# Bidirectional mixing with an expert-tile FFN: the floor of the denominator moved into the product with the reciprocal's seed

## What was changed

1. DVE no longer writes the floored denominator. `max(den, floor)` is the first half of one DVE operation whose second half multiplies by the seed; it replaces the DVE floor (one for one) and POOL's den*seed product. It stands at the end of the group, after the division of r.
2. ACT makes the seed from the unfloored sum, in two operations where there was one: relu(bits(den) - bits(floor)), then seed_top - that.
3. ACT's next own exp follows the seed and waits for DVE's new product.
4. POOL adds beta (16 x) in place of DVE.
5. For batches 0 to 2 POOL adds the upper half of the selected row to the lower half, and DVE reduces 128x1024 elements in place of 128x2048.
6. Two small tables are made at the start (three DVE operations on 32 columns).

```diff
 # ACT
-    a.wait_ge(s["denominator_floored"], k)
+    a.wait_ge(s["denominator_seeded"], k)
     a.activation(own_ps, kbuf[:, shares[k] % 2, :], ACT.Exp, bias=ul[:, l, m:m + 1])
 def seed(k):
-    a.wait_ge(s["denominator_floored"], k + 1)
-    a.activation(F[:, i, 0, :].bitcast(i32), G[:, i, 0, :].bitcast(i32), ACT.Copy, scale=-1.0, bias=SEED)
+    a.wait_ge(s["denominator_summed"], k + 1)
+    a.activation(F[:, i, 0, :], own_ps.bitcast(i32), ACT.Relu, bias=below[:, l, m, b:b + 1])
+    a.wait_ge(s["seed_ready"], 2 * k + 1)
+    a.activation(F[:, i, 0, :].bitcast(i32), F[:, i, 0, :], ACT.Identity, scale=-1.0,
+                 bias=seed_top[:, l, m, b:b + 1])
 # slots and mix: seed(k - 1) now stands before own_exp(k)
 # POOL, seeded(k)
-    g.wait_ge(s["seed_ready"], k + 1)
-    g.tensor_tensor(EU[:, i, :], G[:, i, 0, :], F[:, i, 0, :], ALU.mult).then_inc(s["denominator_seeded"], 1)
+    g.wait_ge(s["seed_ready"], 2 * k + 2)
 # POOL, rows(t)
     g.tensor_tensor(xf[:, c1, :], xf[:, c1, :], gam[:, :], ALU.mult).then_inc(s["gamma_applied"], 1)
+    g.wait_ge(s["gamma_applied"], t)
+    g.tensor_tensor(xf[:, c1, :], xf[:, c1, :], bet[:, :], ALU.add).then_inc(s["beta_applied"], 1)
 # POOL, select_slice
+    if n == TC:
+        g.wait_ge(s["slice_selected"], b + 1)
+        g.tensor_tensor(xf[:, :, 0:C // 2], xf[:, :, 0:C // 2], xf[:, :, C // 2:C], ALU.add).then_inc(s["halves_added"], 1)
 # DVE
-def floor_under(k):
-    nc.vector.tensor_scalar(G[:, i, 0, :], own_ps, floor[:, l, m, b:b + 1], None, ALU.max).then_inc(s["denominator_floored"], 1)
+def seeded_denominator(k):
+    v.wait_ge(s["denominator_summed"], k + 1)
+    v.wait_ge(s["seed_ready"], 2 * k + 2)
+    nc.vector.scalar_tensor_tensor(EU[:, i, :], own_ps, floor[:, l, m, b:b + 1], F[:, i, 0, :],
+                                   ALU.max, ALU.mult).then_inc(s["denominator_seeded"], 1)
 # DVE, weigh_and_divide (and the same order in rows)
     add_own(w)
     first_factor(r)
-    floor_under(w)
     second_factor(r)
     gate_input(r)
+    seeded_denominator(w)
 # DVE, rows(t)
-    v.wait_ge(s["gamma_applied"], t - 1)
-    nc.vector.tensor_tensor(xf[:, c2, :], xf[:, c2, :], bet[:, :], ALU.add).then_inc(s["beta_applied"], 1)
 # DVE, gather(b)
-    v.wait_ge(s["slice_selected"], b + 1)
-    nc.vector.tensor_reduce(xb, xf[:, :, :].rearrange("p c (t j) -> p c j t", j=SLICE), axis=AX, op=ALU.add)
+    v.wait_ge(s["slice_selected"] if lo < TC else s["halves_added"], b + 1)
+    nc.vector.tensor_reduce(xb, xf[:, :, 0:C if lo < TC else C // 2].rearrange("p c (t j) -> p c j t", j=SLICE), axis=AX, op=ALU.add)
```

More of the change, by code:

```diff
@@ L132, in build_program @@
         floor = sb("floor", [P, 2, CT, B], f32)
+        below = sb("below", [P, 2, CT, B], f32)
+        seed_top = sb("seed_top", [P, 2, CT, B], f32)
         wl = sb("wl", [P, 2, CT], f32)
@@ L195, in build_program @@
                  "own_exp_scaled edge_set forward_scanned backward_scanned own_value_ready "
-                 "denominator_summed denominator_floored numerator_summed seed_ready denominator_seeded "
+                 "denominator_summed floors_made numerator_summed seed_ready denominator_seeded "
                  "numerator_seeded factor_squared first_factor_applied quotient_ready gate_tanh_ready "
@@ L202, in build_program @@
                  "beta_applied signs_ready signs_matched tile_scores_ready chain_step range_step "
-                 "tile_chosen slice_selected slice_ready ranges_updated chosen_turned chosen_copied "
+                 "tile_chosen slice_selected halves_added slice_ready ranges_updated chosen_turned chosen_copied "
                  "tables_looked_up tables_copied ranges_turned ranges_reduced range_looked_up offset_ready "
@@ L555, in seed @@
                 i = k % 2
-                a.wait_ge(s["denominator_floored"], k + 1)
-                a.activation(F[:, i, 0, :].bitcast(i32), G[:, i, 0, :].bitcast(i32), ACT.Copy, scale=-1.0, bias=SEED).then_inc(s["seed_ready"], 1)
+                b, m, l = steps[k]
+                a.wait_ge(s["denominator_summed"], k + 1)
+                a.activation(F[:, i, 0, :], own_ps.bitcast(i32), ACT.Relu, bias=below[:, l, m, b:b + 1]).then_inc(s["seed_ready"], 1)
+                a.wait_ge(s["seed_ready"], 2 * k + 1)
+                a.activation(F[:, i, 0, :].bitcast(i32), F[:, i, 0, :], ACT.Identity, scale=-1.0,
+                             bias=seed_top[:, l, m, b:b + 1]).then_inc(s["seed_ready"], 1)
             def squares(k):
@@ L562, in squares @@
                 a.wait_ge(s["numerator_seeded"], k + 1)
+                a.wait_ge(s["denominator_seeded"], k + 1)
                 if k >= 1 and steps[k - 1][2] == 0:
@@ L579, in slot @@
                     exponentials(shares[k])
-                own_exp(k)
                 if k >= 1:
                     seed(k - 1)
+                own_exp(k)
                 if steps[k][2] == 0:
@@ L593, in _ @@
             a.wait_ge(s["mixing_scales_ready"], 3)
+            a.wait_ge(s["floors_made"], 2)
             slot(0)
@@ L602, in _ @@
                 squares(k - 2)
+                seed(k - 1)
                 own_exp(k)
-                seed(k - 1)
                 if steps[k][2] == 0:
@@ L684, in mix @@
                         exponentials(shares[scan])
-                    own_exp(scan)
                 if weigh is not None and i < PAIRS:
                     seed(weigh)
+                if scan is not None:
+                    own_exp(scan)
                 if weigh is not None and steps[weigh][2] == 0:
@@ L1029, in _ @@
             v.wait_ge(s["mixing_scales_ready"], 3)
+            low = below[:, :, :, :].rearrange("p l m b -> p (l m b)")
+            link(nc.vector.tensor_copy(low, flat[3].bitcast(i32)))
+            nc.vector.tensor_scalar(seed_top[:, :, :, :].rearrange("p l m b -> p (l m b)"), low, -1.0, SEED, ALU.mult, ALU.add).then_inc(s["floors_made"], 1)
+            nc.vector.tensor_scalar(low, low, -1.0, None, ALU.mult).then_inc(s["floors_made"], 1)
+            v.wait_ge(s["mixing_scales_ready"], 3)
             slot(0)
@@ L1056, in rows @@
                 scan, w, r = mixes
-                if third:
-                    v.wait_ge(s["gamma_applied"], t - 1)
-                    nc.vector.tensor_tensor(xf[:, c2, :], xf[:, c2, :], bet[:, :], ALU.add).then_inc(s["beta_applied"], 1)
                 if start:
@@ L1118, in gather @@
                                                  .broadcast_to([P, (TC - lo) * TILES, SLICE]), ALU.mult))
-                v.wait_ge(s["slice_selected"], b + 1)
-                nc.vector.tensor_reduce(xb, xf[:, :, :].rearrange("p c (t j) -> p c j t", j=SLICE),
+                v.wait_ge(s["slice_selected"] if lo < TC else s["halves_added"], b + 1)
+                nc.vector.tensor_reduce(xb, xf[:, :, 0:C if lo < TC else C // 2].rearrange("p c (t j) -> p c j t", j=SLICE),
                                         axis=AX, op=ALU.add).then_inc(s["slice_ready"], 1)
```

## The computation

```python
# per channel, scan over T in both directions
a = a * decay + exp(min(k, 30)) * v          # nf, nb
b = b * decay + exp(min(k, 30))              # df, db
euk = exp(min(u + k, 30))
num = nf + nb - ekv + euk * v
den = df + db - ek + euk
out = sigmoid(r) * (num / max(den, 1e-8)) * (0.8 + 0.2 * tf)
# layer 0: FP4-quantised gate/up, silu(gate) * up, down, RMS norm, residual
# layer 1: layer norm (gamma, beta); the signs of xn choose one of 64 tiles of 8 dims per token;
x_slice = take_along_axis(xn, tok_dims)      # the 8 dims of the chosen tile
# then a 16-knot spline on x_slice, whose range is the min and max over all tokens of the tile; residual
```

## Baseline

| | before |
|---|---|
| median of 3 (us) | 632.58 (631.15 to 633.32) |
| profiled execution: time / span (us) | 631.02 / 629.3 |
| PE, DVE, ACT, POOL busy (us) | 402.3, 505.9, 308.8, 345.0 |
| share of the chain that ended last | DVE 47%, PE 26%, issue 15%, ACT 5%, POOL 3% |

### Profiler output for the unedited kernel

How to read it: one execution, slowest core, us unless ns; L and a number is a source line. 1 busy time by engine, 2 the same in 40 slices (tenths; PEclk the granted TensorE clock), 3 DMA queues, 4 the chain that set the end, 5 groups by cost and what they waited for, 6 DMA issues and landing times.

```text
span 629.3 us, 5734 instructions
## 1 busy us (share of the span) xinstructions
PE 402.3 (64%) x1731; PEld 175.9 (28%) x1731; DVE 505.9 (80%) x737; ACT 308.8 (49%) x590; POOL 345.0 (55%) x280
## 2 busy tenths in 40 slices
PE   0000055756968696787888967878889999994200
PEld 0000012322423243333333423333334445441100
DVE  3799999998999886996988859969888685125886
ACT  2663554446734664355546743445467433346104
POOL 2658688667766662643656626436556431245237
PEclk9999998877978988887889978878899999998555
DMA  7400001100005010000000100000002100000004
GB/s 261 167 17 17 17 34 28 57 17 0 18 1 218 17 67 1 18 1 17 17 1 17 68 1 17 1 17 1 1 0 74 67 0 1 1 33 1 0 1 103
DMA packets 12783, 21.88 MB, mean 35 GB/s; under 512 B 2960, under 2 KB 3152, under 8 KB 12752
## 3 DMA queue, kind: packets, MB, share of 16 engines
q1 hardware_dynamic: 11312, 21.48, 9.6%
q0 software_dynamic: 1440, 0.04, 0.7%
HBM read 17.28 MB, written 4.24 MB: 34 GB/s over the span
## 4 chain that ended last, share of the span: by engine, by line
DVE 47%; PE 26%; issue 15%; ACT 5%; POOL 3%; DMA 2%; SPq 1%; POOLq 0%; DVEq 0%; ACTq 0%
DVE F L930 11%; DVE G L937 9%; PE ps L760 6%; PE ps L761 6%; PE ps L762 6%; DVE ps L954 3%; DVE F L946 3%; PE ps L847 2%; PE ps L848 2%; PE ps L849 2%; POOL out L509 2%; DVE Tg L1173 2%; DVE xs L1120 2%; DMA xTb<-in_xT 2%; DVE ps L982 2%
## 5 line engine op out<-in xcount | busy, mean ns | idle before, releaser
L760 PE MATMUL ps<-base_hi,wg_hi 128*128 128x512 f16 x352 | 148.0, 420 | 96.6 <-DVE Tg L1173 74.5
L761 PE MATMUL ps<-base_lo,wg_hi 128*128 128x512 f16 x352 | 146.8, 417 | 0.0
L762 PE MATMUL ps<-base_hi,wg_lo 128*128 128x512 f16 x352 | 145.9, 415 | 0.0
L488 POOL TENSOR_TENSOR h_lo<-Tg,h_hi 128x512 f16<-128x512 f32 x44 | 52.6, 1196 | 139.8 <-ACT h_hi L713 139.6
L760 PEld LDWEIGHTS ps<-base_hi,wg_hi 128*128 128x128 f16 x352 | 37.0, 105 | 154.1 <-DVE Tg L1173 84.0
L937 DVE TENSOR_TENSOR_SCAN G<-ps,F 128x512 f32<-128x512 f32 x64 | 78.9, 1274 | 1.1
L847 PE MATMUL ps<-wd_hi,h_hi 128*128 128x512 f16 x176 | 68.7, 390 | 14.7 <-DVE xf L1082 12.6
L713 ACT ACTIVATE h_hi<-Tg 128x512 f16<-128x512 f32 x44 | 27.6, 628 | 87.4 <-DVE Tg L1177 87.4
L848 PE MATMUL ps<-wd_lo,h_hi 128*128 128x512 bf16 x176 | 68.6, 390 | 0.0
L849 PE MATMUL ps<-wd_hi,h_lo 128*128 128x512 f16 x176 | 68.3, 388 | 0.0
L762 PEld LDWEIGHTS ps<-base_hi,wg_lo 128*128 128x128 bf16 x352 | 37.3, 106 | 50.8 <-issue 16.3
(11 more groups left out here) (165 smaller groups left out, 840.2 us busy)
## 6 DMA issues: line engine op xcount, KB each, us to landing
kbuf<-in_kT SPq DMA_DIRECT2D x20, 256.0 KB, 3.0
xTb<-in_xT SPq DMA_DIRECT2D x4, 1024.0 KB, 6.0
z<-in_x SPq DMA_DIRECT2D x4, 1024.0 KB, 9.5
out<-z SPq DMA_DIRECT2D x16, 256.0 KB, 2.7
h_lo<-in_gu_pack SPq DMA_DIRECT2D x1, 704.0 KB, 6.6
xf<-in_gu_scale SPq DMA_DIRECT2D x1, 704.0 KB, 7.8
z<-in_dn_pack SPq DMA_DIRECT2D x1, 640.0 KB, 11.9
h_hi<-in_dn_scale SPq DMA_DIRECT2D x1, 640.0 KB, 12.7
```

Of the source, the lines that this page charges most:

```text
L488: g.tensor_tensor(h_lo[:, j, :], Tg[:, j % 2, :], h_hi[:, j, :], ALU.subtract).then_inc(s["hidden_low"], 1)
L760: nc.tensor.matmul(dst, wg_hi[:, m, cols], base_hi[:, m, :], start=(m == 0), stop=False)
L761: nc.tensor.matmul(dst, wg_hi[:, m, cols], base_lo[:, m, :], start=False, stop=False)
L762: return nc.tensor.matmul(dst, wg_lo[:, m, cols], base_hi[:, m, :], start=False, stop=(m == CT - 1))
```

## Timing with the edit

Slower: a run takes 1.2% more time than it did.

The changed kernel took 639.89 us (median of 4 runs, 639.21 to 641.63) against 632.95 us before (median of 4 as well, 631.15 to 634.22): ratio 1.0121, 95% interval 1.0097 to 1.0145. It is slower by 6.9 us.

The account below looks back on a forecast made before the run. VectorE was taken to bound the kernel where mixing steps run (47% of the chain of waits). The terms, -8 us gained, +9 lost and -1.5 relief, gave about 632 us, no change, range 625 to 639.

Parts of the forecast that it names:

- 8 us gained: On VectorE: beta (753 ns x16) and half of three reductions of 3.85 us leave it, -8 us in the sum.
- 9 us lost: VectorE waiting for the seed, the start's 0.6 us and GpSimd's slower beta in the tail, 0.5 us: +9 us.
- 1.5 us of relief for GpSimd: GpSimd loses its product; 1 to 2 us of waits for its exp-times-value product may come back, -1.5 in the sum.
- The new product: VectorE's product in place of the floor: same shape, PSUM input, should cost the floor's 742 ns a step.
- where no division stands between: Between sum and scan: two ScalarE operations and the product start the scan 1.4 us later, three times, 4 us at most.
- the steps with a division between: Seed nearly hidden there: 0.3 us for some ten steps of one kind, 0.1 for twenty others; 4 to 5 us lost.
- The place: The mixing steps' seed path: VectorE now needs the seed before the scans, and the wait falls there.
- Beta off VectorE: Of VectorE's betas, 753 ns x16, only those in the down stages matter: 3 to 4 us gained.
- The halved reductions: Three VectorE reductions: two stand between mixing steps, about 4 us off, and perhaps 0.5 from the third.
- The side: Whole-kernel odds: faster 0.38, within 0.3% 0.32, slower 0.30.
- the strongest alternative: Faster, 0.38: seed ready in time at every step with a division, only 4 us without one lost; 627 us.

## Review

### Why the prediction was wrong

The forecast was 632 us and no change, from some 8 us gained, 9 us lost and 1.5 us of relief for GpSimd. It was 639.9 us: slower, and 0.9 us outside the range of 625 to 639.

The step that failed is the 8 us of gain, from beta (the layer norm's addition) on GpSimd and from the shorter reductions on VectorE. The sum counted busy time taken off VectorE as time taken off the path. The runs show no gain from either: with the seed and floor changed alone the kernel took 639.6 us, with beta and the reductions changed too 639.9. Without those 8 us the same sum would have given 640 us.

The main cause of the loss is the second ScalarE operation of the seed, which the change put between the sum of the denominator and VectorE's product. With the whole change kept and only the two operations (relu against the floor's bits, then the subtraction) made one, the kernel took 632.6 us against 632.75 before, instead of 639.9. VectorE's idle time before the product fell from 7.5 to 2.2 us, and before the combining operation of the down stage from 10.0 to 5.9 us. With the seed and floor changed and nothing else, the kernel took 639.6 us, so the other two parts of the change aren't needed for the loss and don't soften it.

Point by point:

- The new product was to cost what the floor cost: right, 747 ns against 742.
- VectorE was to need the seed before the scans, 1.4 us where no division stands between: right in mechanism and nearly in size. The distance from the start of the sum to the first scan grew by 1.56 us (1.46 to 3.02), and VectorE idles there 1.59 us for ScalarE; this comes three times, 4.8 us. For the steps with a division between, 4 to 5 us were forecast over some thirty steps; VectorE idles before the product at eight of them, 0.27 to 0.47 us each and 2.6 us in all. The seed and floor alone cost 6.9 us against 9 less 1.5 forecast. That these are so close is in part luck: the sum had too much in one place and nothing in the next.
- The place was half missed. ScalarE has a second client behind the seed: in the down stage its tanh stands after the seed, so the extra 0.7 us delayed the tanh, and VectorE's wait there went from 0.67 to 1.35 us in six of eight cases, 5.3 to 9.4 us in all. The forecast looked only at who waits for the seed, not at who stands behind it on its engine.
- The 8 us of gain, by part. Beta off VectorE was priced at 3 to 4 us gained; beta on GpSimd alone made the kernel 2.8 us slower (635.5 against 632.75), though 1.7 us of that stand in its profile before the first beta. The halved reductions were priced at 4.5 us; alone they gave 632.1 against 632.75, which is no measurable gain, because behind the first of them VectorE then waited 1.15 us for TensorE's block and its next cap of the side tensor took 0.95 us in place of 0.42. Busy time taken from an engine was counted as time taken from the path, without asking what ends the next wait.
- That GpSimd's beta also costs VectorE time was not in the sum. With beta in front of it, GpSimd's residual addition comes later and falls on VectorE's first operation of the next batch, the cap of the side tensor. After the change, this is GpSimd and VectorE at the passage to batch 1:

```profile
235.54 1.27 POOL L461 TENSOR_TENSOR xf<-xf,bet 128x512 f32<-128x512 f32 x1
236.77 1.27 POOL L466 TENSOR_TENSOR z<-z,xf 128x512 f32<-128x512 f32 x1
236.89 1.43 DVE L929 TENSOR_SCALAR E<-kbuf 128x512 f32<-128x512 f32 x1
239.02 1.22 DVE L943 TENSOR_TENSOR_SCAN F<-ps,E 128x512 f32<-128x512 f32 x1 [0.70 <-ACT E L543]
```

  The cap, 0.42 us where it runs freely, took 1.43 us and ended 0.28 us behind GpSimd's addition; before, that addition ran from 233.66 to 234.93 and the cap at 234.83 took 0.42. The scan after it starts 3.08 us later than before, where the preceding `mixed` was 2.06 us later: 1.0 us lost here. With the seed and floor changed alone this stretch loses nothing (2.7 us late before and after it). The Trainium skill, page "SBUF — State Buffer", section "Who interferes with whom", says of a VectorE operation in a two-port mode and a GpSimd operation that whoever issues first gets the shared ports for the whole instruction and "the other **fully blocks**"; this trace agrees, with 0.42 us grown to 1.43 behind a GpSimd addition that had started 0.12 us earlier, though no view shows in which mode the cap ran.
- GpSimd's relief was to give back 1 to 2 us: the move of the product with a one-operation seed did gain 3.3 us alone (629.7 against 632.98), but the named wait doesn't show it. Outside the startup VectorE's waits for the exp-times-value product were 0.79 us twice before and 0.78 and 0.79 us in that run. The 3.4 us wait for it in the startup goes away too when only beta is moved and GpSimd keeps its other product, so it isn't relief. Where the 3.3 us come from stays open: the profile of that run is only 1.3 us shorter, and 0.6 of it is there at the fourth mixing step, in the startup.
- The side was misjudged too: the strongest alternative was said to be the faster one. The largest loss, the wait of the steps without a division, had been worked out from rows, while the gains were assumed to pass through; that should have put the weight on slower.

The parts add up to more than the whole (6.9 + 2.8 - 0.7 = 9.0 against 6.9). Most of that is the startup: at the fourth mixing step the kernel with beta alone stands 1.69 us late in its profile, the one with the shorter reductions alone 0.15 us, the one with the seed and floor alone 0.11 us, and the whole change 0.11 us and not the sum of these. No run isolates the startup. With a one-operation seed the whole took 632.6 us and the kernel without beta and the shorter reductions 629.7, so there these two cost 2 to 3 us.

### What to carry to other kernels

When an operation moves to an engine that must now wait inside its own stream, price the whole producer chain between its last input and it, hand-overs included: here one extra operation of 0.7 us per step on an engine that is half idle turned a 0.5% gain into a 1.1% loss. Then look at what stands behind the new work in the producer's fixed order, not only at who waits for its result. And count time taken off a busy engine only up to the next wait for somebody else.

### What the runs showed of the hardware that was not expected

A VectorE operation can be held up for all of a long GpSimd operation, and some tenths of a us decide here which one is held. In the startup, VectorE's second cap, after the change:

```profile
21.45 6.00 POOL L433 TENSOR_TENSOR xf<-xf,h_hi 128x2816 bf16<-128x2816 f16 x1 [6.57 <-ACT h_hi L533]
22.01 5.72 DVE L929 TENSOR_SCALAR E<-kbuf 128x512 f32<-128x512 f32 x1
```

and before:

```profile
21.64 0.42 DVE L916 TENSOR_SCALAR E<-kbuf 128x512 f32<-128x512 f32 x1
21.91 5.53 POOL L432 TENSOR_TENSOR xf<-xf,h_hi 128x2816 bf16<-128x2816 f16 x1 [7.38 <-ACT h_hi L527]
...
46.96 5.02 POOL L439 TENSOR_TENSOR z<-h_hi,z 128x2560 bf16<-128x2560 f16 x1 [0.54 <-ACT z L527]
...
47.29 4.97 DVE L906 TENSOR_SCALAR wg_lo<-wg_lo 128x1024 uint16<-128x1024 uint16 x1
```

The cap starts before GpSimd's subtraction and takes 0.42 us, or 0.56 us after it and takes 5.72. The kernel before pays for GpSimd's other long subtraction instead (a mask operation of 0.41 us took 4.97), so at the fourth mixing step the two kernels are level again (0.11 us apart). The 5.72 us cap is there in the profiles with the seed and floor alone, with beta alone and in both with the one-operation seed, but not with the halves alone, where the cap began 0.04 us ahead of GpSimd. Beta alone has both stalls, and stands 1.7 us late from there on. It is a reason to be wary of differences of 2 us in this kernel. It does not explain the 7 us of the second ScalarE operation: the kernel with one operation has the 5.72 us cap too.
